# Decoder layer on one core: self-attention with scores in both orientations and V as the stationary operand, first norm and first keys between the batches

## What was changed

Scores are made in both orientations. With queries on partitions they only give the row maxima. With keys on partitions (one group per strip of 32 rows) they go straight to the exponential; the maxima are subtracted inside PSUM by small products of the broadcast maximum with a negated identity. One fp16 array holds the high half of the queries in the first 16 rows of each strip of 32 and the low half in the others. The weights then already have keys on partitions: V (fp32, 32 columns, half of them zeros) is the stationary operand, each group writes its own strip of 32 output partitions, and a stationary operand of ones gives the sums. The output is in the layout of the projection. The loop over batches is written out, in one block with cross-attention; norms 0 to 11 and the first keys and queries are made between batches 4 and 15, norms 12 to 15 among the first cross-attention scores.

Not shown: the new buffers and their offsets, the DMA of x in four parts and of Wo in eight, the doubling of the weights' columns, and the cross-attention code, which moves and stays as it was.

```diff
+        prob = [at(o, f"prob{i}", [T, 2, NJ, T], F32)
+                for i, o in enumerate((VREG + 16384, VREG + 19968, EREG + 12000))]
...
+        vs = at(EREG, "vs", [T, (NB * NG * 2 + 1) * DH_S], F32)
...
+        ones48 = at(FOLD + 1216, "ones48", [T, 3 * DH_S], F32)
...
+        NORMS = {8: (0, 1), 9: (2, 3), 10: (4, 5), 11: (6, 7), 13: (8, 9), 14: (10, 11)}
+        STATS = {7: 0, 9: 1, 12: 2}
+        START = {b: [("k", b - 4)] for b in range(4, NB)}
+        START[10] += [("q", 0)]
+        START[11] += [("q", 1)]
+        N_START = NGRP + 2
+
+        LATE_NORMS = {2: 12, 3: 13, 4: 14, 5: 15}
...
+                def self_scores(b, r):
+
+                    u = 2 * b + r
+                    if u:
+                        pe.wait_ge(h_mx, u)
+                    for jj in range(2):
+                        for n, kb in enumerate((kb_hi, kb_lo)):
+                            mm = pe.matmul(psum[:, jj, 0:NG * T].rearrange("p (g t) -> p g t", g=NG),
+                                           lhsT=qs[:, 2 * r + jj, batch_tokens(b, P)], rhs=kb[:, :, batch_tokens(b)],
+                                           start=(n == 0), stop=(n == 1))
+                    mm.then_inc(h_s, 1)
+
+                def scores_turned(b, r):
+
+                    u = 2 * b + r
+                    if u:
+                        pe.wait_ge(h_exp, u)
+                    for n, kb in enumerate((kb_hi, kb_lo)):
+                        for gg in range(2):
+                            g = 2 * r + gg
+                            of = slice(g * DPAD, (g + 1) * DPAD)
+                            pe.matmul(psum[:, 2 + gg, 0:NJ * T].rearrange("p (j t) -> p j t", j=NJ),
+                                      lhsT=kb[of, g, batch_tokens(b, P)], rhs=qs[of, :, batch_tokens(b)],
+                                      start=(n == 0), stop=False, tile_position=(g * DPAD, 0))
+                    pe.wait_ge(h_mx, 2 * b + 2)
+                    for gg in range(2):
+                        for j in range(NJ):
+                            col = (j % 2) * NG + 2 * r + gg
+                            mm = pe.matmul(psum[:, 2 + gg, j * T:(j + 1) * T],
+                                           lhsT=mx[b % 2][:, j // 2, col:col + 1].broadcast_to([T, P]),
+                                           rhs=neg16[:, :], start=False, stop=(j == NJ - 1))
+                    mm.then_inc(h_st, 1)
+
+                def weighted_v(b):
+
+                    pe.wait_ge(h_exp, 2 * b + 2)
+                    if b:
+                        pe.wait_ge(h_nrm, b)
+                    for half in range(2):
+                        for jp in range(2):
+                            for g in range(NG):
+                                i = ((b * NG + g) * 2 + 1 - jp) * DH_S
+                                lhsT = vs[:, i:i + 2 * DH_S] if half == 0 else \
+                                    ones48[:, (1 - jp) * DH_S:(3 - jp) * DH_S]
+                                w = prob[(2 * b + g // 2) % 3][:, g % 2, :, :].rearrange(
+                                    "p (jj jp) t -> p jp jj t", jp=2)[:, jp]
+                                mm = pe.matmul(psum[g * DPAD:(g + 1) * DPAD, 4, half * 2 * T:(half + 1) * 2 * T]
+                                               .rearrange("p (jj t) -> p jj t", jj=2), lhsT=lhsT, rhs=w,
+                                               start=(jp == 0), stop=(jp == 1), tile_position=(0, g * DPAD))
+                    mm.then_inc(h_av, 1)
+
+                def project(b):
+                    pe.wait_ge(h_nrm, b + 1)
+                    if b:
+                        pe.wait_ge(h_add, b)
+                    for jj in range(2):
+                        mm = pe.matmul(psum[0:T, 5, 0:D], lhsT=attT[:, jj, :], rhs=wo32[jj][:, :],
+                                       start=(jj == 0), stop=(jj == 1))
+                    mm.then_inc(h_wop, 1)
+
+                def norm_transposes(b):
+                    pe.wait_ge(l_n, b + 1)
+                    if b:
+                        pe.wait_ge(l_lo, b)
+                    for k in range(2):
+                        mm = pe.transpose(psum[:, 6, k * T:(k + 1) * T], rows[b % 2][0:T, k * P:(k + 1) * P],
+                                          ident[0:T, 0:T])
+                    mm.then_inc(l_t, 1)
...
+                def start_task(b, x):
+                    what, index = START[b][x]
+                    number = start_number(b, x)
+                    if number:
+                        pe.wait_ge(st_free, number)
+                    if what == "k":
+
+                        pe.wait_ge(s_staged, 3 + min(-(-(index + 1) * KC // CH), NKEY // CH))
+                        key_product(7, 0, index).then_inc(st_full, 1)
+                    else:
+                        pe.wait_ge(l_lo, -(-(index + 1) * QB // T))
+                        query_product(7, 0, index * QB).then_inc(st_full, 1)
+
+                def self_attention():
+                    pe.wait_ge(s_split, 8)
+                    for c in range(NQC):
+                        project_chunk(c)
+                    pe.wait_ge(s_pl, 9 * NQC)
+                    pe.wait_ge(s_mask, 3)
+                    pe.wait_ge(s_wo, 128)
+                    pe.wait_ge(s_prep, 1)
+                    self_scores(0, 0)
+                    self_scores(0, 1)
+                    for b in range(NB):
+                        norms = NORMS[b] if b in NORMS else ()
+                        scores_turned(b, 0)
+                        if b + 1 < NB:
+                            self_scores(b + 1, 0)
+                        if b:
+                            weighted_v(b - 1)
+                        scores_turned(b, 1)
+                        if b + 1 < NB:
+                            self_scores(b + 1, 1)
+                        if norms:
+                            norm_transposes(norms[0])
+                        if b in START:
+                            start_task(b, 0)
+                        if b:
+                            project(b - 1)
+                        if norms:
+                            norm_transposes(norms[1])
+                        if b in START and len(START[b]) > 1:
+                            start_task(b, 1)
+                    weighted_v(NB - 1)
...
+                self_attention()
+                pe.wait_ge(st_free, N_START)
+                for i, (f, n, s) in enumerate(steps()[0:LEAD]):
+                    if i < 2:
+
+                        pe.wait_ge((h_mx, h_exp)[i], 2 * NB)
+                    if (n, s) == (-1, 10):
+                        pe.wait_ge(l_lo, NB)
+                    step(n, s)
+                    if i == 0:
+                        project(NB - 1)
+                    if i in LATE_NORMS:
+                        norm_transposes(LATE_NORMS[i])
+                pe.wait_ge(s_init, 3)
...
+                def exp_weights(b, r):
+                    u = 2 * b + r
+                    a.wait_ge(h_st, u + 1)
+                    if u >= 3:
+                        a.wait_ge(h_av, (u - 3) // 2 + 1)
+                    a.activation(prob[u % 3][:, :, :, :].rearrange("p g j t -> p g (j t)"), psum[0:T, 2:4, 0:NJ * T],
+                                 ACT.Exp, scale=DH_S ** -0.5).then_inc(h_exp, 1)
+
+                def roots(i):
+                    of = rstd[:, 4 * i:4 * i + 4]
+                    a.wait_ge(s_agg, 6 * i + 5)
+                    a.activation(of, of, ACT.Sqrt).then_inc(s_sq, 1)
...
+                def self_attention():
+                    split_weights()
+                    a.wait_ge(s_mask, 2)
+                    a.wait_ge(s_zero, 4)
+                    for c in range(NQC):
+                        evacuate_chunk(c)
+                    for b in range(NB):
+                        norms = NORMS[b] if b in NORMS else ()
+                        exp_weights(b, 0)
+                        if b - 1 in STATS:
+                            roots(STATS[b - 1])
+                        exp_weights(b, 1)
+                        if norms:
+                            norm_high(norms[0])
+                        if b in START:
+                            start_task(b, 0)
+                        if norms:
+                            norm_high(norms[1])
+                        if b in START and len(START[b]) > 1:
+                            start_task(b, 1)
+
...
+                    if f + LEAD == 1:
+                        roots(3)
+                    if f + LEAD in LATE_NORMS:
+                        norm_high(LATE_NORMS[f + LEAD])
...
+                def maxima(b, r):
+                    u = 2 * b + r
+                    v.wait_ge(h_s, u + 1)
+                    if b >= 2:
+
+                        v.wait_ge(h_st, 2 * b - 2)
+                    v.tensor_reduce(mx[b % 2][:, r, :].rearrange("p (j g) -> p j g", j=2),
+                                    psum[0:T, 0:2, 0:NG * T].rearrange("p j (g t) -> p j g t", g=NG),
```

(263 more changed lines are left out.)

387 lines of the change are left out of this document (98 added, 289 removed).

## The computation

```python
x: (16, 112, 256)   ctx: (16, 375, 192)   f32
# self-attention: 16 heads of 16, 4 key/value groups, one softmax per batch and head
q = (x @ Wq).reshape(B, T, 16, 16)
k = (x @ Wk).reshape(B, T, 4, 16)
v = (x @ Wv).reshape(B, T, 4, 16)
k = jnp.repeat(k, 4, axis=2)
v = jnp.repeat(v, 4, axis=2)
scores = jnp.einsum('bqhd,bkhd->bhqk', q, k) * 16 ** -0.5
weights = softmax(scores, axis=-1)
out = jnp.einsum('bhqk,bkhd->bqhd', weights, v).reshape(B, T, 256) @ Wo
x = layernorm(x + out)
# cross-attention: 8 heads of 128, every query sees all 6000 context rows
x = layernorm(x + cross_attention(x, ctx, Wq, Wk, Wv, Wout, bout))
# feed-forward 256 -> 1024 -> 256, weights rounded to -1, 0, 1
x = layernorm(x + gelu(x @ ternary(W1).T + b1) @ ternary(W2).T + b2)
```

## Where the time went without the edit

| | value |
|---|---|
| median of 3 runs | 2500.25 us (2495.31 to 2506.93) |
| the profiled execution, its own time | 2508.73 us |
| span of its profile | 2507.0 us |
| PE / PEld busy | 2373.6 us (95%) / 2141.5 us (85%) |
| DVE / ACT / POOL busy | 2067.6 us (82%) / 1888.5 us (75%) / 1832.2 us (73%) |
| mean granted TensorE clock | 0.973 of full speed |
| start of the first attention scores, first cross-attention scores | 50.04 us, 263.56 us |

### One profiled run, no edit

The page is one execution under the profiler, slowest core; times in us unless marked ns, Lnnn a source line. Parts: engine busy times, 40 slices in busy tenths (PEclk is TensorE's granted clock), DMA queues, the critical chain, the costliest instruction groups (busy, mean ns, idle before and its releaser), DMA issues. The chain is left out here.

```text
span 2507.0 us, 68994 instructions
## 1 busy us (share of the span) xinstructions
PE 2373.6 (95%) x28842; PEld 2141.5 (85%) x28842; DVE 2067.6 (82%) x2365; ACT 1888.5 (75%) x2215; POOL 1832.2 (73%) x1094
## 2 busy tenths in 40 slices
PE   6999899999999999999999999999999999998687
PEld 4786699889988998899888998999899988998575
DVE  6465688888888888888888888888888888888876
ACT  3333588888888888888887888888888888888235
POOL 7301288878888888788877887888788888999401
PEclk9697999999999999999999999999999999999899
DMA  6200100000000000000000000000000000011211
GB/s 176 87 0 0 31 4 6 12 4 6 6 10 6 6 6 10 6 6 4 13 6 5 6 12 4 6 6 13 4 6 6 4 6 6 8 54 50 61 48 30
DMA packets 32828, 46.47 MB, mean 19 GB/s; under 512 B 2112, under 2 KB 26144, under 8 KB 32544
## 3 DMA queue, kind: packets, MB, share of 16 engines
q1 hardware_dynamic: 32544, 42.35, 5.8%
HBM read 28.91 MB, written 13.43 MB: 17 GB/s over the span
## 5 line engine op out<-in xcount | busy, mean ns | idle before, releaser
L1096 POOL TENSOR_TENSOR e_lo<-ring,e_hi 128x1024 f16<-128x1024 f32 (+1 forms) x672 | 1400.5, 2102 | 190.8 <-ACT ring L875 164.0
L953 DVE TENSOR_TENSOR run_max<-psum,run_max 128x1024 f16<-128x1024 f32 (+1 forms) x616 | 738.6, 1199 | 265.3 <-ACT ring L860 264.9
L860 ACT ACTIVATE ring<-psum 128x1024 f32<-128x1024 f32 (+1 forms) x672 | 674.1, 1003 | 223.1 <-PE psum L703 142.2
L974 DVE SCALAR_TENSOR_TENSOR ring<-ring,psum 128x1024 f32<-128x1024 f32 (+1 forms) x672 | 794.8, 1188 | 8.2 <-PE psum L799 8.1
L722 PE MATMUL psum<-v_main,e_hi 128*128 128x129 f16 x4032 | 718.9, 220 | 10.2 <-POOL e_lo L1096 10.2
L703 PE MATMUL psum<-qx_hi,k_hi 128*128 128x256 f16 x2632 | 718.3, 273 | 8.3 <-DVE run_max L953 7.3
L724 PE MATMUL psum<-v_main,e_hi 128*128 128x128 f16 x4032 | 719.4, 222 | 0.0
L726 PE MATMUL psum<-v_main,e_lo 128*128 128x129 f16 x4032 | 717.4, 219 | 1.1 <-issue 1.1
L703 PE MATMUL psum<-qx_lo,k_hi 128*128 128x256 f16 x2632 | 718.1, 273 | 0.0
L703 PE MATMUL psum<-qx_hi,k_lo 128*128 128x256 f16 x2632 | 718.1, 273 | 0.0
L875 ACT ACTIVATE ring<-ring 128x1024 f32<-128x1024 f32 (+1 forms) x672 | 695.4, 1035 | 3.5 <-DVE ring L974 2.9
(11 more groups left out here) (174 smaller groups left out, 3037.2 us busy)
## 6 DMA issues: line engine op xcount, KB each, us to landing
o_scratch<-o_buf SPq DMA_DIRECT2D x56, 129.0 KB, 2.7
raw<-o_scratch SPq DMA_DIRECT2D x16, 451.5 KB, 3.7
stage<-in_ctxT SPq DMA_DIRECT2D x6, 500.0 KB, 4.1
stage<-in_ctxT SPq DMA_DIRECT2D x12, 250.0 KB, 4.9
w_scratch<-wall SPq DMA_DIRECT2D x1, 2304.0 KB, 10.0
wall<-w_scratch SPq DMA_DIRECT2D x6, 384.0 KB, 3.9
scratch<-in_xT SPq DMA_DIRECT2D x1, 1792.0 KB, 7.3
res<-in_x SPq DMA_DIRECT2D x1, 1792.0 KB, 16.4
```

Source lines behind the costliest of these rows:

```text
L860: a.activation(ring[:, f % SLOTS, 0:n], pair(f)[:, 0:n], ACT.Copy).then_inc(s_kept, 1)
L953: ins = v.tensor_tensor(run_max[:, 0:n], pair(f)[:, 0:n], run_max[:, 0:n], ALU.max)
L974: v.scalar_tensor_tensor(slot, slot, LIFT, psum[:, 6, 0:QB].unsqueeze(1).broadcast_to([P, t, QB]), ALU.add, ALU.subtract).then_inc(s_sub, 1)
L1096: g.tensor_tensor(e_lo[f % NEL][:, 0:n], slot, e_hi[f % NEH][:, 0:n], ALU.subtract).then_inc(s_lo, 1)
```

## Timing with the edit

Change in run time: -3.1%.

| | before | after |
|---|---|---|
| median | 2498.55 us (4 runs, 2495.31 to 2506.93) | 2422.88 us (4 runs, 2421.85 to 2424.98) |
| ratio, 95% interval | | 0.9693 (0.9668 to 0.9719) |
| profiled execution, span of its profile | 2508.73 us, 2507.0 us | 2421.85 us, 2420.1 us |
| first attention scores start | 50.04 us | 42.02 us |
| first cross-attention scores start | 263.56 us | 168.60 us |

The kernel is 3.1% faster. The profiled spans differ by 86.9 us, since the profiled execution of before was one of its longer ones; they split into -8.0 us ahead of the stage, -86.9 us in it, and +8.1 us behind it.

The account below looks back on a forecast made before the run. TensorE was taken to bound the stage: batches of 136 us plus moved work of 24 us make 160 us in place of 213.52 us, about 53 us less, with some 3 us given back: 2450 us, between 2415 and 2490 us.

Parts of the forecast that it names:

- TensorE limits the stage, and its new work counts at the high clock: Between first attention and first cross-attention scores: TensorE is the limit, busy 195.28 of 213.52 us; new products priced at high-clock spacings.
- with hand-overs and some time at the low clock: Per batch: the allowance that takes 7.1 us of products to 8.5 us.
- A batch costs 8.5 us, and sixteen 136 us: Self-attention batches: 3.0 + 1.0 + 2 + 1.1 = 7.1 us of products, 8.5 us with hand-overs and low clock; sixteen make 136 us.
- The strips run side by side: Products with V and ones: the four column strips overlap, so 16 fp32 products of 224 columns take about 2 us.
- The feared 7.7 us: Strongest opposite case: strips run one after the other, 0.48 us per product, a batch 12.8 us, the kernel about 2519 us.
- Both sets of scores cost 3.0 us: Per batch: two sets of eight 448-column score products, each following the last after 0.19 us, cost about 3.0 us.
- The moved work costs 24 us: Keys, transposes of norms and queries moved between the batches: 17 us of TensorE, 24 us with the waits they bring.
- The last norms give back 3 us: Last norms, moved in among the cross-attention scores, give back some 3 us of the saving.
- The rest keeps its order and its work: Outside the stage from first attention scores to first cross-attention scores, the kernel was claimed to keep its order and work.

## Afterwards

### Why the prediction was right, and the terms that were off

The forecast was 2450 us, between 2415 and 2490 us, and faster; measured were 2422.88 us against 2498.55 us. The direction held, and so did the limit that the forecast named, TensorE. The gain was 75.7 us where about 50 us were forecast, and its largest single part, the clock, stood in the forecast without a reason.

**Main cause.** The stage from the first self-attention scores to the first cross-attention scores went from 213.5 us to 126.6 us (profiled spans: 2507.0 us and 2420.1 us). Two causes of about the same size stand behind the batches: TensorE is granted the high clock nearly throughout, and it does less and overlaps more per batch. Before, its granted clock was 0.77 of full speed over the stage, moving between its two levels, 1.2 and 2.4 GHz; after, 0.97, and 1.00 from 70 us on. That the low clock cost time is shown by the kernel before with four extra fp16 products per half-batch, which nobody reads: it took 2472.1 us against 2497.0 us, at a clock of 0.96 over the stage, which shrank from 213.5 us to 179.1 us. Counting 3.5 us that the extra products still cost, about 38 us of the stage's 86.9 us were clock. The profiled execution of before was one of its longer ones; by the medians it is 24.9 + 3.5 = 28 us of 75.7 us, and the interval of that ratio leaves 12 to 42 us for the 24.9 us. Of the stage's other 49 us, 14.2 us came from moving the norm and the keys between the batches: with both put back behind them the stage was that much longer. About 35 us are left for the products themselves. No run took them alone, but the traces give as much: a batch at the high clock went from 8.77 us to 6.61 us, and 16 x 2.16 us are 34.6 us.

**TensorE limits the stage, and its new work counts at the high clock.** The limit was right: TensorE was busy for 117.4 of the 126.6 us. The forecast priced all new work at the high clock and added 1.4 us per batch "with hand-overs and some time at the low clock". But the sixteen batches of before took 186.2 us at a clock of 0.76, and at 8.77 us each they would take 140.3 us: up to 45.8 us of the forecast saving came from assuming that the low clock would go, and no sentence says why it should. That it went was luck as far as the forecast is concerned. Some 3 us were still lost after, from 44 to 51 us, where a 448-column product took 0.58 us in place of 0.35 us.

The Trainium skill, "TensorE: Matmul & The Clock Gate", in its Part 1 on the clock gate, says of TensorE that "the default state is throttled, and activity releases the throttle". The trace agrees in so far as a kernel with more matrix work was granted the higher clock. It also shows that the busy share of a profile does not tell the clock: 48.3 of 50 us busy stood beside a clock of 0.60, and 48.2 of 50 us beside 1.00. At the low clock the same products last longer and cover the waits, so TensorE looks as busy while it passes less.

**A batch costs 8.5 us, and sixteen 136 us.** This is the term that was most off. Forecast were 7.1 us of products and 1.4 us on top; the products took about 6.1 us and what came on top 0.5 us, 6.61 us for a batch. Sixteen of these are 105.8 us, but the batches as a whole take more, since the first ones meet the low clock and the last ones wait for VectorE: with the norm and the keys put back behind them they lasted 115.7 us, 20 us less than forecast.

**The strips run side by side.** Right: 16 fp32 products of 224 columns took 1.65 us, forecast 2 us. With the same products ordered so that a strip's four follow each other they took 4.00 us and the kernel 2458.35 us, 35.5 us more. The feared 7.7 us did not come even then, because the last two products of a strip still overlap the first two of the next. The price behind the 7.7 us was also too high: it took the 1.10 us that the output projection lasts for its cost, where the next product starts 0.94 us after it (156.13 to 157.07), which makes 0.41 us and not 0.48 us per product of 224 columns:

```profile
157.07 0.93 PE L364 MATMUL psum<-ident,scratch 112*112 112x112 f32 x8
```

The Trainium skill, "TensorEngine Tiling (Array Packing)", under Key Properties, says that tiles operate independently and that different tiles can load weights and multiply in parallel; the 1.65 us and 4.00 us agree.

**Both sets of scores cost 3.0 us.** Too high: the turned scores use two row strips side by side, so that four of them take 0.48 us where four of the others take 0.8 us, and the two sets together take about 2.6 us.

**The moved work costs 24 us.** Too high. With it put back behind them the batches alone took 115.7 us, and the stage with it between them takes 126.6 us, 10.9 us more. A batch with a key product takes 7.07 us, only 0.46 us more than a bare one, since most of the 1.08 us falls into waits. The terms of the stage were forecast as 136 + 24 = 160 us and measured as 115.7 + 10.9 = 126.6 us.

**The last norms give back 3 us.** Too low: from the first cross-attention scores to the end the kernel takes 8.1 us longer. With norm and keys behind the batches again that part was 9.4 us shorter, the stage 14.2 us longer, 4.8 us in all, and the median 7.9 us longer (2430.76 us). So the interleaving is worth 5 to 8 us of 76.

**The rest keeps its order and its work.** Wrong for the start. The weights now load first and x in four parts; the first scores start 8.0 us sooner. With one load of x ahead of the weights the kernel took 2433.93 us, 11.1 us more, and the first scores came 11.1 us later: TensorE's first product waited 5.3 us longer, and it waited another 4.1 us for VectorE, which had split x and the weights 9.7 us later.

**The misses together.** The stage came out 33.4 us shorter than forecast and the start 8.0 us, the part behind them 5.1 us longer, 36 us in all against the 27 us by which 2450 us was too high. The rest is the base: the stage of 213.5 us was read from an execution of 2508.7 us and taken off a median of 2500.25 us.

Open: which of the removed or added instructions keeps the clock high after was not isolated; the run with added products shows only that the clock of the kernel before could be raised without removing any.

### To carry to other kernels

Read the granted clock of a stage beside its busy time: where TensorE is busy nearly all the time at a clock below full, part of that time is the clock's, and a rewrite may win or lose it as a whole. Here a kernel with 128 more matrix products was 25 us faster. When a forecast prices new work at the high clock, it should say why the clock will be high, and what the time is if it is not. Products that use a strip of the array should be ordered so that neighbours lie in different strips (here 1.65 us against 4.00 us for sixteen). What one instruction costs is the distance of two starts, not its duration.

### What the runs showed of the hardware

- The spread of a kernel can go with its clock: eleven runs of the kernel before lay between 2489.81 us at a mean clock of 0.982 and 2519.15 us at 0.967, four of the kernel after between 2421.85 and 2424.98 us at 0.986 to 0.989.
- At a granted clock of 1.00, one fp32 instruction with 32 stationary columns and 224 moving ones follows another of its own strip after 0.19 us; going round four strips, 32 of them took 1.65 us, 0.052 us each.
- VectorE's reciprocal of 128x224 elements took 1.56 us, four times the product of the same shape (0.39 us):

```profile
83.01 1.56 DVE L938 RECIPROCAL rden<-psum 128x224 f32<-128x224 f32 x1 [0.59 <-PE psum L486]
...
84.61 0.39 DVE L942 TENSOR_TENSOR attT<-psum,rden 128x224 f32<-128x224 f32 x1
```
